# The last pass of a four-layer graph network: two accumulating matmuls in place of a VectorE add and transposes, GpSimd for centering and scaling

### What is the reference?

```python
def _layernorm(x, axis=-1, eps=1e-05):
    m = jnp.mean(x, axis=axis, keepdims=True)
    v = jnp.var(x, axis=axis, keepdims=True)
    return (x - m) / jnp.sqrt(v + eps)

def _L3_gnn_ref(node_features, edge_features, W_msg, b_msg, W_upd, b_upd, eps, src, tgt):
    src_feats = node_features[src]
    msg_in = jnp.concatenate([src_feats, edge_features], axis=-1)
    messages = jax.nn.gelu(msg_in @ W_msg + b_msg)
    agg = jax.ops.segment_sum(messages, tgt, num_segments=node_features.shape[0])
    h = (1.0 + eps) * node_features + agg
    out = jax.nn.gelu(h @ W_upd + b_upd)
    return out
...
x = _layernorm(x + _L0_gnn_ref(...))
x = _layernorm(x + _L1_gnn_ref(...))
x = _layernorm(x + _L2_gnn_ref(...))
x = _layernorm(x + _L3_gnn_ref(...))
```

### Which lines change?

`ident_e` is the identity times (1+eps), made once. In pass 4, TensorE forms each transposed block by two accumulating matmuls, x against `ident_e` and the sums against `ident`. VectorE's add ahead of it goes. The row sums get two buffers; ScalarE turns them into means; GpSimd subtracts the mean and, seven pairs behind, multiplies by the inverse deviation, each as one operation on 128 x 512. VectorE sums the squares one step later than before, and runs the Newton steps in the third and fourth pair of a batch of four.

```diff
--- before.py
+++ after.py
@@ -194,6 +194,7 @@
 
         ident = sb("ident", [P, P])
         before = sb("before", [P, P])
+        ident_e = sb("ident_e", [P, P])
         spare = sb("spare", [P, EG])
         spare_i = sb("spare_i", [P, EG], I32)
         zeros = sb("zeros", [P, 2 * NG * D])
@@ -248,7 +249,8 @@
         hid = [sb(f"hid{p}", [P, TILES * P]) for p in two]
         msg = [sb(f"msg{p}", [P, 4 * D + 2]) for p in two]
         summed = [sb(f"summed{p}", [P, EG * (D + 1)]) for p in range(SLOTS)]
-        tot = sb("tot", [P, G])
+        tot = [sb(f"tot{p}", [P, NG]) for p in two]
+        mean = [sb(f"mean{p}", [P, NG]) for p in two]
         ssq = sb("ssq", [P, 2, G])
         var = sb("var", [P, 2, G])
         seed = sb("seed", [P, 2, G], I32)
@@ -312,6 +314,7 @@
         t_copied = event("t_copied", CHUNKS)
         g_done = event("g_done", CHUNKS)
         g_used = event("g_used", {1: 3, 2: 3})
+        mean_done = event("mean_done", {4: 1})
         gelu_done = event("gelu_done", {4: 1})
         gate_done = event("gate_done", {1: 3})
         rn_done = event("rn_done", {1: 3})
@@ -319,7 +322,7 @@
         diff_done = event("diff_done", {1: 3})
         zd_done = event("zd_done", {1: 3})
         cnt_done = event("cnt_done", {3: 2})
-        pre_done = event("pre_done", {3: 1, 4: 1})
+        pre_done = event("pre_done", {3: 1})
         y_done = event("y_done", {1: 3, 2: 1, 3: 3, 4: 1})
         sum_done = event("sum_done", u14)
         cen_done = event("cen_done", u14)
@@ -648,6 +651,27 @@
                     if s.real:
                         for j in range(m // 2, m):
                             gather(ph, s, j)
+
+            def center4(b):
+                pool.wait_ge(mean_done.sem, mean_done.at(4, b))
+                v = groups(y4[:, b.o, :], 0, NG)
+                pool.tensor_tensor(v, v, spread(mean[b.p], NG), ALU.subtract).then_inc(cen_done.sem, 1)
+
+            def scale4(b):
+                pool.wait_ge(newton.sem, newton.at(4, b - b.q, NEWTON - 1))
+                if (b - SLOTS).real:
+                    pool.wait_ge(st_x.sem(b), st_x.at(4, b - SLOTS))
+                rinv = rinv4[:, b.o // BATCH4, b.q * NG:(b.q + 1) * NG].bitcast(F32)
+                pool.tensor_tensor(groups(xn[b.q], 0, NG), groups(y4[:, b.o, :], 0, NG), spread(rinv, NG), ALU.mult
+                                   ).then_inc(ln_done.sem, 1)
+
+            def body4(s):
+                if s.real:
+                    center4(s)
+                if (s - SCALE_SKEW4).real:
+                    scale4(s - SCALE_SKEW4)
+
+            steps(pool, body4, SCALE_SKEW4, unroll=RING4)
             pool.wait_ge(dst_added, 32 * PAIRS * 4)
 
 
@@ -661,7 +685,7 @@
                 last = min(updated[ph], (k + 1) * CHUNK[ph])
                 if k == 0:
                     pe.wait_ge(in_rows.sem(b), in_rows.at(ph, b))
-                    if ph > 2:
+                    if ph == 3:
                         pe.wait_ge(pre_done.sem, pre_done.at(ph, b))
                 if k == 2 and ph == 1:
                     pe.wait_ge(gathered.sem(b), gathered.at(ph, b))
@@ -669,10 +693,14 @@
                 if b.reg is not None or CHUNKS[ph] * b.c + k >= 2:
                     pe.wait_ge(t_copied.sem, t_copied.at(ph, b, k - 2))
                 per = 1 if ph in (1, 3) else 2
-                a = W if ph == 4 else 0
                 for i, g in enumerate(range(k * CHUNK[ph], last, per)):
-                    at = a + g * P // per
-                    t = pe.transpose(pT[:, c, i * P:(i + 1) * P], rows[b.q][:, at:at + P], ident[:, :])
+                    at = g * P // per
+                    o, r = pT[:, c, i * P:(i + 1) * P], rows[b.q]
+                    if ph == 4:
+                        pe.matmul(o, r[:, at:at + P], ident_e[:, :], start=True, stop=False)
+                        t = pe.matmul(o, r[:, RAW + at:RAW + at + P], ident[:, :], start=False, stop=True)
+                    else:
+                        t = pe.transpose(o, r[:, at:at + P], ident[:, :])
                 t.then_inc(t_done.sem, 1)
 
             def update_chunk(ph, b, k):
@@ -881,24 +909,17 @@
                 g = pG[:, bank(4, b, 0), :]
                 act.activation(g, g, ACT.Gelu_apprx_tanh).then_inc(gelu_done.sem, 1)
 
+            def mean4(b):
+                act.wait_ge(sum_done.sem, sum_done.at(4, b))
+                if (b - 2).real:
+                    act.wait_ge(cen_done.sem, cen_done.at(4, b - 2))
+                act.activation(mean[b.p][:, :], tot[b.p][:, :], ACT.Copy, scale=1.0 / D).then_inc(mean_done.sem, 1)
+
             def square4(b):
                 act.wait_ge(cen_done.sem, cen_done.at(4, b))
                 if (b - 2).real:
                     act.wait_ge(ssq_done.sem, ssq_done.at(4, b - 2))
                 act.activation(sq[b.p][:, 0:NG * D], y4[:, b.o, :], ACT.Square).then_inc(sq_done.sem, 1)
-
-            def scale4(b, half):
-
-                if half == 0:
-                    act.wait_ge(newton.sem, newton.at(4, b - b.q, NEWTON - 1))
-                    if (b - SLOTS).real:
-                        act.wait_ge(st_x.sem(b), st_x.at(4, b - SLOTS))
-                rinv = rinv4[:, b.o // BATCH4, b.q * NG:(b.q + 1) * NG].bitcast(F32)
-                for g in range(half * NG // 2, (half + 1) * NG // 2):
-                    i = act.activation(groups(xn[b.q], g, 1)[:, 0, :], y4[:, b.o, g * D:(g + 1) * D], ACT.Copy,
-                                       scale=rinv[:, g:g + 1])
-                if half == 1:
-                    i.then_inc(ln_done.sem, 1)
 
             def copy_edges(ph, b):
                 act.wait_ge(e_trans.sem, e_trans.at(ph, b))
@@ -989,14 +1010,12 @@
                     square4(s - 1)
                 if (s + 1).real:
                     gelu(s + 1)
-                if (s - SCALE_SKEW4).real:
-                    scale4(s - SCALE_SKEW4, 0)
+                if s.real:
+                    mean4(s)
                 if (s + 2).real:
                     copy_chunk(4, s + 2, 0)
-                if (s - SCALE_SKEW4).real:
-                    scale4(s - SCALE_SKEW4, 1)
-
-            steps(act, body4, SCALE_SKEW4, ahead=3, unroll=RING4)
+
+            steps(act, body4, 1, ahead=3, unroll=RING4)
 
 
         @block.vector
@@ -1019,6 +1038,7 @@
             dve.tensor_scalar(eps1p[:, :], eps1[:, :], 1.0, None, ALU.add).then_inc(prep_w, 1)
             dve.tensor_tensor(bias[:, 0:256], bias[:, 0:256], bias_hh[:, :], ALU.add).then_inc(prep_w, 1)
             dve.wait_ge(prep_w, 4)
+            dve.tensor_scalar(ident_e[:, :], ident[:, :], eps1p[:, 0:1], None, ALU.mult)
             zc = bias[:, D:2 * D]
             dve.tensor_scalar(zc, zc, -1.0, None, ALU.mult).then_inc(prep_w, 1)
 
@@ -1345,12 +1365,6 @@
             steps(dve, body3, 5, ahead=3)
 
 
-            def eps_x_plus_sums(b):
-                dve.wait_ge(in_rows.sem(b), in_rows.at(4, b))
-                r = rows[b.q]
-                dve.scalar_tensor_tensor(r[:, W:W + NG * D], r[:, 0:NG * D], eps1p[:, 0:1],
-                                         r[:, RAW:RAW + NG * D], ALU.mult, ALU.add).then_inc(pre_done.sem, 1)
-
             def gelu_plus_x(b):
                 dve.wait_ge(gelu_done.sem, gelu_done.at(4, b))
                 if (b - RING4).real:
@@ -1365,12 +1379,9 @@
 
             def row_sums4(b):
                 dve.wait_ge(y_done.sem, y_done.at(4, b))
-                dve.tensor_reduce(tot[:, 0:NG], groups(y4[:, b.o, :], 0, NG), AX_X, ALU.add).then_inc(sum_done.sem, 1)
-
-            def center4(b):
-                dve.wait_ge(sum_done.sem, sum_done.at(4, b))
-                v = groups(y4[:, b.o, :], 0, NG)
-                dve.scalar_tensor_tensor(v, spread(tot, NG), -1.0 / D, v, ALU.mult, ALU.add).then_inc(cen_done.sem, 1)
+                if (b - 2).real:
+                    dve.wait_ge(mean_done.sem, mean_done.at(4, b - 2))
+                dve.tensor_reduce(tot[b.p][:, :], groups(y4[:, b.o, :], 0, NG), AX_X, ALU.add).then_inc(sum_done.sem, 1)
 
             def newton4(b, k):
 
@@ -1401,21 +1412,15 @@
                 i.then_inc(newton.sem, 1)
 
             def body4(s):
-                f = s - 1
+                f = s - 2
                 half = NEWTON // 2
 
                 def newton_of_batch(first_k, last_k):
-                    if s.q in (1, 2) and (s - (BATCH4 + s.q)).real:
+                    if s.q in (2, 3) and (s - (BATCH4 + s.q)).real:
                         for k in range(first_k, last_k):
-                            newton4(s - (BATCH4 + s.q), (s.q - 1) * half + k)
-
-                if first(s):
-                    eps_x_plus_sums(s)
-                    eps_x_plus_sums(s + 1)
-                newton_of_batch(0, 1)
-                if (s + 2).real:
-                    eps_x_plus_sums(s + 2)
-                newton_of_batch(1, 2)
+                            newton4(s - (BATCH4 + s.q), (s.q - 2) * half + k)
+
+                newton_of_batch(0, 2)
                 if s.real:
```

(5 more changed lines are left out.)

### Where does the old version spend its time?

One profiled execution on the slowest core, in us unless ns is written; L12 is line 12 of the kernel. 1 busy time (PEld: TensorE's weight loads), 2 busy tenths in 40 slices (PEclk: granted clock), 3 DMA queues, 4 the chain that ended last, 5 costly groups with the idle time before them and its releaser, 6 DMA issues. The chain is left out here.

```text
span 4268.7 us, 75595 instructions
## 1 busy us (share of the span) xinstructions
PE 3022.8 (71%) x16758; PEld 2431.6 (57%) x16758; DVE 2959.2 (69%) x7797; ACT 1627.7 (38%) x4024; POOL 2968.7 (70%) x2361
## 2 busy tenths in 40 slices
PE   2666666668888888888866667666658888884664
PEld 1444444346666666666655556555647777773553
DVE  3444444438787777777757666666659899886888
ACT  0111111124444444444423222222224444445889
POOL 6777777765888888888877777877757777771000
PEclk9999999999999999999977776676679999997777
DMA  9455555545666666666658777777757777764655
GB/s 347 125 134 133 130 129 120 120 91 136 139 140 143 146 140 139 140 141 145 141 119 265 219 219 220 217 219 217 214 126 178 168 174 171 172 150 139 204 199 184
DMA packets 887070, 709.70 MB, mean 166 GB/s; under 512 B 607177, under 2 KB 683182, under 8 KB 886978
## 3 DMA queue, kind: packets, MB, share of 16 engines
q1 hardware_dynamic: 694870, 592.56, 45.9%
q0 software_dynamic: 185024, 90.27, 18.1%
q10 hardware_dynamic: 7084, 25.91, 1.5%
HBM read 406.14 MB, written 302.27 MB: 166 GB/s over the span
## 5 line engine op out<-in xcount | busy, mean ns | idle before, releaser
L595 POOL DMA_INDIRECT sums<-summed,s_rows x784 | 1278.3, 1630 | 406.1 <-issue 243.4
L562 POOL DMA_INDIRECT rows<-sums,g_rows x980 | 982.5, 1003 | 314.6 <-issue 289.4
L675 PE MATMUL pT<-ident,rows 128*128 128x128 f32 x3136 | 573.3, 299 | 239.4 <-DMA rows<-sums,g_rows 122.2
L845 ACT COPY xt<-pT 128x512 f32<-128x512 f32 (+1 forms) x980 | 487.1, 497 | 396.0 <-PE pT L675 381.1
L693 PE MATMUL pG<-w_gru,xt 128*128 128x256 f32 x2352 | 630.5, 391 | 0.0
L675 PEld LDWEIGHTS pT<-ident,rows 128*128 128x128 f32 x3136 | 415.0, 163 | 288.1 <-DMA rows<-sums,g_rows 151.1
L1049 DVE TENSOR_TENSOR same<-keyr,pD 128x512 f32<-128x512 int32 (+1 forms) x392 | 214.2, 546 | 457.2 <-PE pG L765 446.8
L693 PEld LDWEIGHTS pG<-w_gru,xt 128*128 128x128 f32 x2352 | 462.9, 197 | 94.2 <-issue 5.8
L699 PE MATMUL pG<-bias,ones 65*128 65x256 bf16 (+1 forms) x686 | 254.4, 371 | 368.8 <-ACT xt L845 364.9
L562 POOL DMA_INDIRECT rows<-x,g_rows x392 | 382.0, 974 | 120.8 <-issue 100.9
L701 PEld LDWEIGHTS pG<-w_u,xt 128*128 128x128 f32 x2744 | 392.9, 206 | 12.1
(11 more groups left out here) (129 smaller groups left out, 6236.0 us busy)
## 6 DMA issues: line engine op xcount, KB each, us to landing
x_nodes<-xn SPq DMA_DIRECT2D x294, 256.0 KB
rows<-x_nodes SPq DMA_DIRECT2D x294, 256.0 KB
keyr<-key_rows SPq DMA_DIRECT2D x196, 256.0 KB
sums<-zeros SPq DMA_DIRECT2D x98, 512.0 KB
rows<-sums SPq DMA_DIRECT2D x196, 256.0 KB
rows<-sums SPq DMA_DIRECT2D x98, 512.0 KB
sums<-zeros SPq DMA_DIRECT2D x98, 260.0 KB
rows<-sums SPq DMA_DIRECT2D x98, 260.0 KB
```

Of the source, the lines that this page charges most:

```text
L562: pool.indirect_dma_start(to[:, 0, :], None, src, bass.IndirectOffsetOnAxis(g_rows[:, b.c, col:col + 1], 0)).then_inc(done.sem(b), 16)
L595: pool.indirect_dma_start(dst, bass.IndirectOffsetOnAxis(s_rows[:, b.c, col:col + 1], 0), summed[b.q][:, at:at + n], None, compute_op=ALU. ...
L675: t = pe.transpose(pT[:, c, i * P:(i + 1) * P], rows[b.q][:, at:at + P], ident[:, :])
L845: act.copy(xt[c][:, 0:n], pT[:, c, 0:n]).then_inc(t_copied.sem, 1)
```

### How long did it take before?

| | before |
|---|---|
| time, median of 3 runs | 4257.84 us (4256.17 to 4259.0) |
| the profiled execution, its time / its span | 4270.43 us / 4268.7 us |
| busy over the whole span: TensorE matmul, VectorE, ScalarE, GpSimd | 3022.8, 2959.2, 1627.7, 2968.7 us |
| the last pass, first VectorE work to the end | 3876 to 4268.7 us |
| in 4080 to 4140 us: TensorE, VectorE, ScalarE, GpSimd busy, of 60 us | 36.1, 54.1, 54.1, 0.0 us |
| granted TensorE clock there, share of full speed | 0.78 |

### Faster or slower?

The kernel now needs 1.5% more time.

The kernel takes 4327.07 us (median of 4 runs, 4324.07 to 4332.82) where the kernel before takes 4257.70 us: a ratio of 1.0153 with a 95% interval of 1.0135 to 1.0172, about 69 us slower.

The account below looks back on a forecast made before the run. Two once-per-pair loops were to bound the last pass: y through GpSimd, about 4.9 us, and TensorE's, 5.3 or near 4.0. Together about 5.0 us a pair, 111 us more less some 5 of drain: 4365 us (4310 to 4435).

Parts of the forecast that it names:

- The main cause: Last pass: y, square and row sums, ScalarE's mean, GpSimd's centering and queued scaling form a once-per-pair loop, about 4.9 us.
- The loop: Last pass, from one y to the slot freed for the next: 4.6 us summed, about 4.9 with hand-overs.
- hand-overs: Between the engines of the loop through y and GpSimd: some 0.3 us a pair on top of 4.6 us.
- the mean's step: ScalarE's mean in the y loop: about 0.3 us, an estimate below the 0.34 of a 64-element scaling.
- the 1.13: GpSimd's centering and scaling: 1.13 us each for 512 elements, scaled from an affine_select of 128 elements at 283 ns.
- TensorE's loop: Last pass: sixteen transposing records (2.83 us), copy 0.57, bias 0.48, update 1.41; 5.3 us a pair, near 4.0 at upper clock.
- The 5.0 us a pair: Last pass, both loops together, clock mostly held up: about 5.0 us a pair, 98 x 1.13 = 111 us more.
- The shorter drain: End of the last pass: some 5 us less, taken off the 111 us more.
- The reading of the kernel before: Last pass before the change: 3.87 us a pair, bounded by ScalarE, whose largest item was eight scalings at 2.12 us.

### Why was the prediction right in direction and range, and 38 us too high?

The forecast was 4365 us (4310 to 4435), slower with a chance of 0.93; measured were 4327.07 us against 4257.70 before.

**The main cause was named.** The slowdown is a loop that passes once per pair: VectorE forms y, sums squares and rows, ScalarE forms the mean, GpSimd centers, GpSimd scales the pair seven behind, and only that frees the slot, in a ring of eight, for the next y. In the trace one such round takes 4.48 us (4.24 to 4.55 once the ring is full), where a pair took 3.87 before on average. Two independent runs show it: with GpSimd's two operations swapped, nothing else, the kernel took 4277.1 us, a ratio to before of 1.0023 in place of 1.0153; with twelve buffers for y in place of eight (and the third set of square sums and deviations that they need), the ratio was 1.0037.

**The loop was sized 0.4 us too long.** The forecast came to 4.9 us, 4.6 of work and 0.3 of hand-overs. GpSimd's operations took 1.04 us, not 1.13, and the mean's step 0.28; that the 1.13, scaled up from another operation on another shape, came so near was luck. The hand-overs had no room of their own: from start to start the three VectorE steps were 0.70, 0.70 and 0.72 us and the two of GpSimd 1.00 and 1.08, which is hardly more than the records' durations. The step that failed is this term: 4.9 us forecast, 4.48 measured, and a mean of 4.37 over the pass.

**TensorE's loop was rightly named, and its size left open.** The forecast was 5.3 us a pair at the stretch's mean clock, which would have made it the longer loop, or near 4.0 at the upper level. With the long transposes in the kernel before, and centering and scaling left where they were, a pair took 3.81 us at a granted clock of 1.00, and the kernel 4281.6 us, a ratio of 1.0042 (1.0025 to 1.0059). So the 5.3 was wrong and the 4.0 near, the sixteen records for four were real, they alone cost about 0.4% net, and under the longer y loop they were hidden: with the add back on VectorE and plain transposes, the rest of the change in place, the kernel got no faster but took 4354.1 us.

**The 5.0 us a pair** were the two loops taken together, with a clock that was expected to stay up mostly. It stayed up throughout: 1.00 from 3880 to 4300 us. That made 111 us more; in the traces the pass grew by 60 us, of which 97 x (4.37 - 3.79) = 56 are the pairs. The range, 125 us wide, held this error.

**The shorter drain did not come.** Some 5 us were to be saved behind the last update; it took 23.0 us after and 22.1 before. In the timeline of the last 16 us (start us, duration us, engine, line, operation, idle before it), GpSimd scales four pairs in a row and four Newton steps of 32 elements, of which two are shown, take about 1 us each beside it, where others take 0.19:

```profile
4311.45 4.04 POOL L665 TENSOR_TENSOR xn<-y,rinv 128x512 f32<-128x512 f32 x4 [2.18 <-DVE rinv L1411]
4311.50 1.03 DVE L1403 TENSOR_SCALAR seed<-var 128x32 int32<-128x32 int32 x1
4312.57 0.96 DVE L1405 TENSOR_SCALAR rinv<-seed 128x32 int32<-128x32 int32 x1
...
```

**The reading of the kernel before was half right.** The prediction took 3.87 us a pair as one pace that ScalarE sets, its 2.12 us of scalings above all. In the trace no steady pair takes 3.87: from 3960 to 4200 us, 36 pairs take 3.45 to 3.47 us from bias to bias and 26 take 4.49 to 4.50. A stretch of each kind (length; busy us and count of TensorE's matmuls, its weight loads, VectorE, ScalarE, GpSimd; granted clock; DMA share; GB/s), and a GELU from the second:

```profile
4093.00:4106.00 13.00, 6.25 (x48) 5.08 (x46) 12.63 (x30) 13.00 (x42) 0.00 (x0) 1.00 0.60 205
4110.00:4119.00 9.00, 6.35 (x28) 5.38 (x27) 7.68 (x19) 7.02 (x24) 0.00 (x0) 0.50 0.62 218
...
4111.84 0.58 ACT L882 ACTIVATE pG<-pG 128x512 f32<-128x512 f32 x1 [0.99 <-PE pG L701]
```

At 1.00, the upper of TensorE's two clock levels (2.4 GHz), ScalarE is busy without a gap, so there it does bound the kernel. At 0.50 (1.2 GHz) it has gaps, 7.0 us busy of 9: it waits 0.99 us for the weight matmul ahead of GELU, and TensorE's next bias matmul in turn waits 1.33 us for ScalarE's copy: the two engines wait for each other. So the 56 us are a net figure. At the upper level the change took a pair from 3.46 to 4.40 us, 0.94 more, of which 0.58 go when the y loop is opened (3.82 us a pair with GpSimd's two operations swapped) and 0.36 are TensorE's loop. It gave back the stretches at the lower level, an estimated 26 x 1.03 / 62 = 0.43 us a pair. After the change the scaling stood in the y loop on another engine, and there queued behind an operation that needs the newest mean.

### What carries over to other kernels?

Moving work off the fullest engine helps only if it leaves the loop that sets the pace; walk the ring once, from the write of a buffer to its release, over every engine and every in-order queue on the way, and add it up. An operation on old data (the scaling seven pairs behind) should not stand in an engine's program behind one that waits for the newest data if its end releases a buffer; swapping the two, or four more buffers, was worth 1.2 to 1.3% here. When a loop is opened, look for the next one before expecting more: here TensorE's 3.8 us a pair waited right below. And look whether a mean pace is one pace: the 3.87 us a pair before were 3.46 and 4.49, with different limits.

### What did the runs show of the hardware?

VectorE and GpSimd held each other up, and not on every operation. Beside a GpSimd operation, VectorE's Newton steps of 32 elements took 0.96 to 1.06 us in place of 0.17 to 0.19, the one-input steps among them; with (1+eps)x and the sums added on VectorE again and centering on GpSimd, that add of two SBUF tensors took 1020 ns on average in place of 747, and the centering 1223 in place of 1042. The row and square sums (673 to 678 ns in every run) and the forming of y, which reads one operand from PSUM (682 to 692 ns), showed none of it. By the Trainium skill, "SBUF — State Buffer", section "SBUF: two separate sides", the two engines share a pair of ports under an exclusive lock, which VectorE needs in a two-port mode, or with two SBUF inputs against a GpSimd operation that reads SBUF, and "the other fully blocks". The trace agrees: a Newton step of 1.05 us that began 0.04 us after a centering ended 0.05 us after it.

TensorE's granted clock in the last pass went with its work there: in the four windows of 60 us from 3960 to 4200 us it was 1.00 in each kernel with sixteen transposing records per pair (busy 41 to 49 us of 60), and 0.61 to 0.83, a mean of stretches at 0.50 and at 1.00, in the kernels with four transposes (busy 32 to 40). Whether it was the amount of work or the kind of record that held it up was not separated.
